# Gathering keys and V' apart in a sparse-attention kernel, with 128-line x and out tiles and a longer front

## The diff under test

The table holds V' alone, and the keys are gathered from the input itself, so the copy of the keys into the table and the special case of the first four tiles are gone; each tile has two indirect DMAs for keys, two for V' and two for adj columns, with 2 KB a row for keys and V', and key buffers come free with the key transposes instead of with the sum over V'. x and out have 128 lines a tile in HBM (the last 14 padding). Twenty adj trees instead of eighteen, and the lists of tiles 9 to 17, stand ahead of the loop. V' of the rest row is put in later, among the first projections. The finished tiles are stored two, one and one a step instead of four in one step.

```diff
-ROWS = T * R
+ROWS = T * P
...
-KV = 4
+KD = 4
+VD = 4
+AD = 4
 XB = 4
...
-EARLY = 4
...
-        kv = sb("kv", [P, KV, CH, 2 * D])
-        kv_flat = kv[:, :, :, :].rearrange("p b c d -> p (b c d)")
-        kv_half = KV // 2 * CH * 2 * D
...
+        key_g = sb("key_g", [P, KD, CH, D])
+        key_flat = key_g[:, :, :, :].rearrange("p b c d -> p (b c d)")
...
+        v_g = sb("v_g", [P, VD, CH, D])
+        adj_g = sb("adj_g", [P, AD, CH, P])
...
-        x_tiles = x.rearrange("(t r) d -> t r d", r=R)
-        out_tiles = out.rearrange("(t r) d -> t r d", r=R)
+        x_tiles = x.rearrange("(t r) d -> t r d", r=P)
+        out_tiles = out.rearrange("(t r) d -> t r d", r=P)
...
-        FIRST = 18
-        TREES = [[18], [19], [20], [21], [22, 23], [24], [25], [26], [27], [28], [29], [30], [31], [32], [33], [34], [35]]
+        FIRST = 20
+        TREES = [[t] for t in range(FIRST, T)]
...
-            return sqrt_of(i) if i >= T - 1 else sqrt_of(i - 1)
+            if i == T:
+                return sqrt_of(i)
+            if i >= T - 2:
+                ready = sqrt_of(T - 3)
+                return ready[:3] if i == T - 2 else ready[3:] + sqrt_of(i)
+            ahead = [sqrt_of(i - k) for k in range(1, 4)]
+            return ahead[0][0:2] if ahead[0] else ahead[1][2:3] if ahead[1] else ahead[2][3:4]
...
         def slot_bank(b):
-            return bank[2] if b < 1 else bank[6]
+            return bank[2] if b < 2 else bank[6]
...
-                sp.dma_start(x_buf[0:R, t % XB, :], x_tiles[t]).then_inc(x_in[t % XB], 16)
...
-                sp.dma_start(out_tiles[t], y_buf[0:R, t % YB, :]).then_inc(stored[t % YB], 16)
...
-            sp.wait_ge(v_ps, UNITS - DC)
-            for nb in range(NB):
-                sp.dma_start(table[nb * 512:(nb + 1) * 512, 0:D], key[nb * 512:(nb + 1) * 512, :]).then_inc(table_in, 16)
...
-            def gather(t):
-                b = t % KV
-                if t % BT == 0:
-                    pool.wait_ge(index_ready, (t // BT + 1) * (2 * CH))
-                if t >= KV:
-                    pool.wait_ge(pv_ps, t - KV + 1)
-                for c in range(CH):
-                    pool.indirect_dma_start(
-                        kv[:, b, c, :], None, table,
-                        bass.IndirectOffsetOnAxis(index[:, t, c:c + 1], 0),
-                        bounds_check=N - 1, oob_is_err=False,
-                    ).then_inc(gathered[b], 16)
-                if t >= KV:
-                    gather_adj(t)
-
...
             def gather_keys(t):
+                b = t % KD
+                if t % BT == 0:
+                    pool.wait_ge(index_ready, (t // BT + 1) * (2 * CH))
+                if t >= KD:
+                    pool.wait_ge(keyT_ps, (t - KD + 1) * CH)
                 for c in range(CH):
                     pool.indirect_dma_start(
-                        kv[:, t, c, 0:D], None, key,
+                        key_g[:, b, c, :], None, key,
                         bass.IndirectOffsetOnAxis(index[:, t, c:c + 1], 0),
                         bounds_check=N - 1, oob_is_err=False,
-                    ).then_inc(gathered[t], 16)
+                    ).then_inc(key_gathered[b], 16)
 
             def gather_values(t):
+                b = t % VD
+                if t >= VD:
+                    pool.wait_ge(pv_ps, t - VD + 1)
                 for c in range(CH):
                     pool.indirect_dma_start(
-                        kv[:, t, c, D:2 * D], None, table.rearrange("n (h d) -> (n h) d", h=2),
-                        bass.IndirectOffsetOnAxis(half_index[:, t, c:c + 1], 0),
-                        bounds_check=2 * N - 1, oob_is_err=False,
-                    ).then_inc(v_gathered[t], 16)
+                        v_g[:, b, c, :], None, table,
+                        bass.IndirectOffsetOnAxis(index[:, t, c:c + 1], 0),
+                        bounds_check=N - 1, oob_is_err=False,
+                    ).then_inc(v_gathered[b], 16)
 
             def gather_adj(t):
-                b = t % KV
-                if t >= KV:
-                    pool.wait_ge(adjT_ps, t - KV + 1)
+                b = t % AD
+                if t >= AD:
+                    pool.wait_ge(adjT_ps, t - AD + 1)
                 for c in range(CH):
                     pool.indirect_dma_start(
                         adj_g[:, b, c, :], None, adj_cols,
                         bass.IndirectOffsetOnAxis(index[:, t, CH + c:CH + c + 1], 0),
                     ).then_inc(adj_gathered[b], 16)
...
-            for t in range(EARLY):
-                gather_keys(t)
-                gather_adj(t)
-                if t + 16 < FIRST:
-                    load_adj(t + 16)
+            for t, units in ((16, 23), (17, 25), (18, 27), (19, 29)):
+                gather_keys(t - 16)
+                gather_adj(t - 16)
+                pool.wait_ge(v_ps, units)
+                load_adj(t)
             for i in range(3):
                 for t in trees_of(i):
                     load_adj(t)
-            pool.wait_ge(spare_sb, KV)
+            pool.wait_ge(spare_sb, VD)
             for i in range(VS):
                 pool.wait_ge(v_stored[i], 16 * V_USES[i])
-            pool.wait_ge(half_ready, CH)
-            for t in range(EARLY):
+            for t in range(VD):
                 gather_values(t)
-            pool.wait_ge(table_in, 16 * NB)
-            for i in range(1, T - KV + 1):
-                for t in trees_of(i + 2):
+            for i in range(T):
+                if i >= 1 and i + VD - 1 < T:
+                    gather_values(i + VD - 1)
+                for t in trees_of(i + 3):
                     load_adj(t)
-                gather(i + KV - 1)
+                if i + KD < T:
+                    gather_keys(i + KD)
+                    gather_adj(i + KD)
...
                 if t == 20:
                     pe.wait_ge(prep_sb, 2 * DC)
                     spread_slots(0)
-            pe.wait_ge(wide_sum_sb, DC)
-            for d in range(DC):
-                mm = nc.tensor.matmul(bank[6][:, :], at_rest[:, d, :], G[:, d, :], start=False, stop=(d == DC - 1))
-            mm.then_inc(spare_ps, 1)
+                if t == 30:
+                    lists(1)
             pe.wait_ge(v_sb, UNITS)
             pe.wait_ge(u_sb, DC)
             for u in range(AHEAD):
                 if u == 1:
-                    lists(1)
-                if u == 2:
                     sum_counts(1)
+                if u == 3:
+                    pe.wait_ge(wide_sum_sb, DC)
+                    for d in range(DC):
+                        mm = nc.tensor.matmul(bank[6][:, :], at_rest[:, d, :], G[:, d, :], start=False, stop=(d == DC - 1))
+                    mm.then_inc(spare_ps, 1)
+                if u == 4:
+                    pe.wait_ge(index_ready, 2 * CH)
+                    spread_slots(1)
                 if u >= 2:
                     pe.wait_ge(q_sb, u - 1)
                 project(u, bank[4 + u % 2])
             pe.wait_ge(q_sb, AHEAD)
-            pe.wait_ge(spare_sb, KV)
+            pe.wait_ge(spare_sb, VD)
...
             def adj_transposes(t):
-                pe.wait_ge(adj_gathered[t % KV], (t // KV + 1) * (16 * CH))
+                pe.wait_ge(adj_gathered[t % AD], (t // AD + 1) * (16 * CH))
                 if t >= 1:
                     pe.wait_ge(adjT_sb, t)
                 if t == 0:
-                    pe.wait_ge(index_ready, 2 * CH)
-                    pe.wait_ge(half_ready, CH)
+                    pe.wait_ge(index_ready, 2 * (2 * CH))
...
             def values(t):
                 pe.wait_ge(probT_sb, t + 1)
-                if t < EARLY:
-                    pe.wait_ge(v_gathered[t], 16 * CH)
+                pe.wait_ge(v_gathered[t % VD], (t // VD + 1) * (16 * CH))
...
-                    act.dma_start(table_blocks[nb][:, :, D:2 * D], v_out[slot]).then_inc(v_stored[slot], 16)
+                    act.dma_start(table_blocks[nb], v_out[slot]).then_inc(v_stored[slot], 16)
...
-            act.wait_ge(spare_ps, 1)
-            act.wait_ge(kv_zeroed, 2)
-            for b in range(KV):
-                nc.scalar.activation(kv[96:P, b, CH - 1, D:2 * D], bank[6][96:P, :], ACT.Copy).then_inc(spare_sb, 1)
-
...
+                if u == 2:
+                    act.wait_ge(spare_ps, 1)
+                    act.wait_ge(gather_zeroed, 1)
+                    for b in range(VD):
+                        nc.scalar.activation(v_g[96:P, b, CH - 1, :], bank[6][96:P, :], ACT.Copy).then_inc(spare_sb, 1)
...
                 reduce_tile(t)
-                if t == FIRST - 2:
-                    value_sums()
...
+                if t == 2 * BT - 1:
+                    number(1)
+                    count(1)
+                    for k in range(PASSES):
+                        take_8(1, k)
+                    shift_bits(1)
+                    shift_lists(1)
+            value_sums()
+            index_slots(1)
             dve.wait_ge(prep_sb, 2 * DC + 2)
             key_bias(0)
...
```

(106 more changed lines are left out.)

## The computation

```python
q = x @ Wq.T + bq
k = key @ Wk.T + bk
v = value @ Wv.T + bv
scores = q @ k.T / sqrt(N)
adj_scores = scores * adj
adj_scores = where(abs(adj_scores) < 1e-05, -1e9, adj_scores)
prob = softmax(adj_scores)
out = layernorm(x + (prob @ v) @ Wm.T + bm)      # rows, no scale or shift
```

## The kernel as it stood

| | before |
|---|---|
| median of three runs | 541.79 us |
| the profiled execution, its span | 544.1 us, 542.2 us |
| busy: PE, DVE, ACT, POOL | 462.2, 328.0, 215.4, 188.9 us |
| moved by DMA | 126.04 MB in 43485 packets |
| from one tile's score matmuls in the chain to the next one's | 386.36 to 394.57 us, 8.2 us a step |

### One profiled run, no edit

How to read it: one execution, slowest core, us unless ns; L and a number is a source line. 1 busy time by engine, 2 the same in 40 slices (tenths; PEclk the granted TensorE clock), 3 DMA queues, 4 the chain that set the end, 5 groups by cost and what they waited for, 6 DMA issues and landing times.

```text
span 542.2 us, 5625 instructions
## 1 busy us (share of the span) xinstructions
PE 462.2 (85%) x1556; PEld 253.6 (47%) x1556; DVE 328.0 (60%) x907; ACT 215.4 (40%) x471; POOL 188.9 (35%) x194
## 2 busy tenths in 40 slices
PE   6999999999997599598784699079999979999871
PEld 3444444444443366264552355046666545665540
DVE  0065544895228268967893587288876763653773
ACT  0233312333331143237433334144655725647473
POOL 2010003006700147724553334105457515544600
PEclk9999999999999699889998889679999979999996
DMA  8999998899999999999999579527467565465623
GB/s 323 304 197 262 285 283 175 209 284 278 274 325 298 372 360 252 278 293 269 232 282 237 169 202 294 177 89 226 131 214 242 182 208 173 146 206 176 223 68 102
DMA packets 43485, 126.04 MB, mean 232 GB/s; under 512 B 5498, under 2 KB 10334, under 8 KB 42426
## 3 DMA queue, kind: packets, MB, share of 16 engines
q0 software_dynamic: 17984, 70.58, 51.3%
q1 hardware_dynamic: 18338, 35.24, 18.9%
q10 hardware_dynamic: 7128, 19.81, 9.8%
HBM read 147.96 MB, written 25.18 MB: 319 GB/s over the span
## 4 chain that ended last, share of the span: by engine, by line
PE 55%; DMA 25%; DVE 8%; ACT 7%; issue 3%; POOL 1%; DVEq 0%; ACTq 0%; POOLq 0%
PE bank L538 20%; DMA x_buf<-x 13%; PE bank L547 11%; DMA kv<-table,index 6%; PE bank L678 6%; PE bank L657 5%; DMA big<-xT 4%; PE bank L636 3%; PE bank L578 3%; PE bank L592 3%; ACT y_buf L895 2%; PE bank L601 1%; ACT L882 1%; DVE big L1049 1%; DVE score L1157 1%
## 5 line engine op out<-in xcount | busy, mean ns | idle before, releaser
L547 PE MATMUL bank<-big,M 128*128 128x456 f32 x288 | 129.5, 578 | 7.9 <-DMA big<-xT 7.9
L421 POOL DMA_INDIRECT kv<-table,index x64 | 66.6, 1041 | 146.0 <-PE bank L678 95.1
L538 PE MATMUL bank<-y_buf,big 128*128 128x512 f32 x256 | 110.9, 593 | 0.0
L456 POOL DMA_INDIRECT adj_g<-adj_cols,index x72 | 77.4, 1074 | 21.9 <-issue 21.6
L538 PEld LDWEIGHTS bank<-y_buf,big 128*128 128x128 f32 x256 | 48.3, 190 | 60.1 <-issue 60.1
L979 DVE TENSOR_TENSOR big<-big 128x1824 bf16<-128x1824 bf16 x36 | 39.6, 1099 | 54.9 <-DMA big<-adj_tiles 54.9
L547 PEld LDWEIGHTS bank<-big,M 128*128 128x128 f32 x288 | 52.7, 202 | 42.3 <-issue 42.3
L657 PE MATMUL bank<-keyT,qT 128*114 128x256 f32 x288 | 69.5, 385 | 0.8 <-ACT keyT L852 0.5
L678 PE MATMUL bank<-kv,probT 128*114 128x512 f32 x140 | 69.1, 617 | 0.0
L657 PEld LDWEIGHTS bank<-keyT,qT 128*114 128x114 f32 x288 | 52.0, 182 | 24.1 <-issue 14.0
L433 POOL DMA_DIRECT2D big<-adj_tiles x36 | 20.6, 576 | 105.6 <-PE bank L538 63.5
(11 more groups left out here) (117 smaller groups left out, 535.4 us busy)
## 6 DMA issues: line engine op xcount, KB each, us to landing
big<-adj_tiles POOLq DMA_DIRECT2D x36, 912.0 KB
x_buf<-x SPq DMA_DIRECT2D x36, 228.0 KB
big<-valueT ACTq DMA_DIRECT2D x8, 1024.0 KB
table<-key SPq DMA_DIRECT2D x8, 1024.0 KB
out<-y_buf SPq DMA_DIRECT2D x35, 228.0 KB
big<-xT SPq DMA_DIRECT2D x7, 912.0 KB
table<-qT ACTq DMA_DIRECT2D x5, 1024.0 KB, 24.3
table<-y_buf ACTq DMA_DIRECT2D x3, 1024.0 KB
```

Source lines behind the costliest of these rows:

```text
L421: pool.indirect_dma_start(kv[:, b, c, :], None, table, bass.IndirectOffsetOnAxis(index[:, t, c:c + 1], 0), bounds_check=N - 1, oob_is_err= ...
L456: pool.indirect_dma_start(adj_g[:, b, c, :], None, adj_cols, bass.IndirectOffsetOnAxis(index[:, t, CH + c:CH + c + 1], 0),).then_inc(adj_g ...
L538: mm = nc.tensor.matmul(bank[4 + t % 2][:, :], col_buf[nb % 2][:, d, k * P:(k + 1) * P], G[:, d, :], start=(d == 0), stop=(d == DC - 1))
L547: mm = nc.tensor.matmul(ps[:, 0:QR], M[:, d, a * P:(a + 1) * P], col_buf[nb % 2][:, d, 0:QR], start=(d == 0), stop=(d == DC - 1))
```

## Forecast, written ahead of the run

The prediction took DMA engines to bound the kernel from about 150 to 350 us, TensorE after 362 us. Sum: 541.8 - 24 (key copy) - 10 (x loads) + 4 (GpSimd) = 512 us, range 492 to 536.

## Timing with the edit

Run time went down by 6.2%.

The changed kernel takes 508.44 us (median of four runs, 507.02 to 509.98), before 543.6 us in four runs, one more than in the table of before: ratio 0.938, 95% interval 0.930 to 0.947. The runs of before spread over 9 us, those of the changed kernel over 3. Some executions fall into a slower state (the 547.52 us of before is one), so ratios and differences are taken from the others, whose median before is 541.79 us here: 33.4 us more than the changed kernel. The profiled execution took 507.02 us with a span of 505.2 us.

A forecast was written before the change was run, and what follows sets the result against it.

The forecast's parts named there:

- The x loads: Loop: x held VectorE up for 24.7 us; 128 lines spread better over 16 engines, stores asked for in smaller groups; 10 us off.
- The key copy: SyncE's queue, 150 to 350 us: dropping the 8.4 MB copy of keys into the table takes 24 us off.
- the very stretch that is short of DMA: About 150 to 350 us, where DMA engines were said to bound the kernel, their share near 1 up to 300 us.
- The longer front: Ahead of the loop: more trees there gain 0, the earlier list 1 removes a wait of the gathers, 0 to 5 us.
- GpSimd: Gathers: 64 more indirect DMAs, some 86 us, fit barely into its 95.1 us wait for TensorE; 4 us charged.
- The other side: Loop: GpSimd sets the pace, doubled descriptors slow transfers, 36 steps of 8.9 plus 1.5 us; near 555 us; slower given 0.07.

## Afterwards

### Why the prediction was right in its sum and wrong in its terms

The forecast was 512 us and the time is 508.4 us, but that they are so close is luck: two terms were off by 16 to 19 us each and cancelled, and one had the wrong sign.

**The main cause.** Transfers of 114 lines ran on 6 of the 16 DMA engines, those of 128 lines run on all 16. With x and out in 128 lines and nothing else changed, the kernel took 511.3 us against 539.5 us, 28.2 of the 33.4 us. With each 114-line transfer merely split into 112 and 2 lines it took 513.4 us against 543.9 us, so it is the spread, not the padding or the place in HBM. With 114 lines put back into the changed kernel it took 527.4 us in place of 508.4. The small end-of-transfer packets count 6 for each 114-line transfer and 16 for each of 128 lines. The rule by which 114 lines get six engines is in the Trainium skill (DMA: Bandwidth & Descriptors, section "Why a DMA increments its semaphore by 16 and not by 1"): the largest number up to 16 that divides the lines; these counts agree. The profile before showed the symptom: DMA share 0.90 at 247 GB/s from 200 to 350 us while transfers took over 30 us; with the 128 lines alone it was 0.97 and 281 GB/s.

**The x loads: the right mechanism, a third of the size.** The prediction took 10 us for the better spread, less than half of the 24.7 us that VectorE waited for x; spreading x and out brought 28.2 us. That wait was the wrong measure, since the six engines also serve the transfers that use all 16: with the 128 lines alone TensorE waited 3.2 us for gathers before the key transposes in place of 14.3 (7.0 with 112 and 2 lines). A 2 KB packet in SyncE's queue took 0.084 us (median), and from 190 to 350 us before there were 13 x loads and 8 stores: 21 x 19 x 0.084 = 34 us on each of six engines in place of 21 x 8 x 0.084 = 14 us, an estimate of 20 us of delay from this stretch. The same numbers say that the six were full, as an estimate: the mean share of 0.91 makes 146 us an engine of these 160, of which x and out are 13 on average; if the other 133 are spread evenly, the six engines had 133 + 34 = 167 us of work in 160 us and the ten others 133. With x alone spread the kernel took 524.4 us, 19.6 us of gain, and x still came late.

**The key copy: 24 us foreseen, 5 to 8 us measured.** The copy does take 25 us of all DMA engines: with it put back into the changed kernel SyncE's queue took 21.0% of 509.3 us in place of 16.2% of 505.2 us. But the kernel took 513.4 us, 5.0 us more (8 by the ratios to the kernel before), the loop began 3.6 us later and ended 4.3 us later. The step that failed was to take a transfer's engine time for path time "in the very stretch that is short of DMA". SyncE asked for the copy from 143 to 185 us, ahead of the loop. The loop's shortage lay on the six engines of the 114-line transfers, and once these are relieved it goes at 9.6 us a step without the copy and 9.7 with it (tiles 9 to 14), with VectorE's trees and lists in the chain of waits. In the kernel before, the copy's price lay at the start of the loop: TensorE waited 7.9 us for xT there. With the shorter front the loop starts at 183.0 us without the copy and at 191.2 us with it; in the changed kernel TensorE waits 1.8 us for xT there and 8.4 us for VectorE, so that the copy's removal shows less. That 8 us are the copy's is read from the traces, from kernels that differ in the gathers too.

**The longer front: 0 to 5 us of gain foreseen, 7 to 9 us lost.** With 18 trees and one list ahead of the loop put back, the kernel took 499.1 us against 508.4 us (9 us less, 7 by the ratios to the kernel before). The prediction asked only whether DMA had room in the front. What failed was VectorE: list 1 takes it some 15 us, two trees follow, and V' of the rest row, which TensorE needs before it goes on, waits behind them; TensorE was busy for 2.8 of 10 us at 170 us, and made V' of the rest row in 6.4 us behind that, with a granted clock of 0.63 over these 10 us, where the other kernel took 3.4 us with 1.00. Which of list and trees costs more was not tried. From tile 4 to 6 the changed kernel got some 4 us back, where the other has a step with two trees.

**GpSimd: 4 us charged, none seen.** Its busy time rose from 189 to 259 us; with 0.3 us before each of the 64 more indirect DMAs that makes 89 us, near the 86 foreseen. In the trace of the changed kernel no wait of TensorE for a gather is left in the loop from 190 to 360 us, and the first eight steps take 7.2 to 8.2 us. GpSimd needs some 9.2 us a tile there (204.1 to 259.5 us for six), more than a step; that it had gathered four tiles ahead may be why nothing waits, though no run took that lead away. The other side, GpSimd as pacemaker at 555 us, did not come.

**What stays open.** 128 lines alone gave 511.3 us, and with the shorter front put back the changed kernel gave 499.1 us. Between these two lie 12 us for the copy, the split gathers with their earlier release of the key buffers, and the stores in ones and twos, all together. By the traces 8 us of it come before tile 0, where the wait for xT behind the copy is gone, and 7 us in the loop between tiles 0 and 35. The gathers and the stores were not tried by themselves, nor the copy with the shorter front.

### What to carry to other kernels

Look at the line count of every transfer: 114 lines meant six engines, and 2 MB of padding, or a second transfer of two lines, was worth 5 to 6% of the time. A DMA share a little below 1 with transfers that take tens of microseconds is a reason to count the engines behind each transfer before counting megabytes. When work is moved into a front that "waits for DMA anyway", check the order on the engine that does it: what stood behind it may be what the next engine is waiting for.

### What was not expected of the hardware

An unevenly spread transfer slows the others by more than its own size: x and out are 17 of 126 MB, and spreading them brought 28.2 us. A transfer instruction on SyncE took up to 8.7 us with 114 lines, where its median is 0.28 us. And 8.4 MB of extra copies from HBM to HBM, asked for from 144 us on beside a full DMA load, cost 5 to 8 us in a kernel whose loop is held up by VectorE at its start.
